# Rotations' matrix exponential: degree twelve with three squarings in place of a Taylor series with five

**Profiler page.** The page is one execution under the profiler, slowest core; times in us unless marked ns, Lnnn a source line. Parts: engine busy times, 40 slices in busy tenths (PEclk is TensorE's granted clock), DMA queues, the critical chain, the costliest instruction groups (busy, mean ns, idle before and its releaser), DMA issues.

```text
span 145.5 us, 2581 instructions; the slowest of 8 cores (144.2 to 145.5 us)
## 1 busy us (share of the span) xinstructions
PE 134.2 (92%) x830; PEld 113.7 (78%) x830; DVE 110.2 (76%) x281; ACT 73.0 (50%) x169; POOL 80.6 (55%) x87
## 2 busy tenths in 40 slices
PE   6978689999999999999999999999999999989920
PEld 2567459887889888888888999888888899969910
DVE  6286767998977857899969832969999721999783
ACT  3048734576652566452544516455635349827610
POOL 7403995859349828999854633467774661000260
PEclk9999999999999999999999999999999999999996
DMA  4989998930000000000000000000000000000001
GB/s 147 199 105 201 384 341 220 274 163 17 5 0 0 2 2 0 5 0 0 0 5 0 0 0 0 7 0 0 0 0 0 0 5 2 0 0 7 0 0 36
DMA packets 3625, 7.73 MB, mean 53 GB/s; under 512 B 790, under 2 KB 1308, under 8 KB 3612
## 3 DMA queue, kind: packets, MB, share of 16 engines
q1 hardware_dynamic: 3612, 7.57, 18.9%
HBM read 7.44 MB, written 0.13 MB: 52 GB/s over the span
## 4 chain that ended last, share of the span: by engine, by line
PE 75%; DVE 11%; DMA 7%; issue 2%; SPq 1%; ACT 1%; POOL 1%; DVEq 0%; ACTq 0%; POOLq 0%
DMA consts<-in_consts 7%; PE ps L955 6%; PE ps L967 6%; PE ps L957 5%; PE ps L956 5%; PE ps L958 5%; PE ps L980 5%; PE ps L983 5%; PE ps L981 5%; PE ps L930 5%; PE ps L1054 5%; PE ps L931 5%; PE ps L1016 3%; PE ps L1010 3%; PE ps L989 2%
## 5 line engine op out<-in xcount | busy, mean ns | idle before, releaser
L352 POOL TENSOR_TENSOR probs_lo<-probs,probs_hi 128x512 fp32r<-128x512 f32 (+3 forms) x40 | 47.8, 1195 | 34.3 <-ACT probs_hi L528 29.0
L524 ACT ACTIVATE probs<-ps 128x512 f32<-128x512 f32 (+3 forms) x40 | 21.4, 534 | 48.0 <-PE ps L967 48.0
L657 DVE TENSOR_TENSOR prob_sums<-prob_sums,probs 128x512 f32<-128x512 f32 (+3 forms) x33 | 30.6, 928 | 5.6 <-ACT probs L524 4.7
L528 ACT ACTIVATE probs_hi<-ps 128x512 fp32r<-128x512 f32 (+3 forms) x40 | 21.2, 530 | 0.0
L609 DVE TENSOR_REDUCE part_max<-ps 128x1 f32<-128x512 f32 x24 | 15.4, 685 | 6.0 <-PE ps L931 5.8
L980 PE MATMUL ps<-probs_hi,xr_hi 128*128 128x512 f32 (+3 forms) x40 | 16.1, 403 | 0.0
L930 PE MATMUL ps<-xt_hi,a_hi 128*128 128x512 f32 (+3 forms) x40 | 14.8, 376 | 1.0 <-DVE part_max L609 0.4
L955 PE MATMUL ps<-a_hi,xt_hi 128*128 128x512 f32 (+3 forms) x40 | 15.7, 393 | 0.0
L967 PE MATMUL ps<-q_hi_max,pos_lo 68*128 68x512 f32 (+6 forms) x40 | 15.3, 382 | 0.0
L957 PE MATMUL ps<-a_hi,xt_lo 128*128 128x512 f32 (+3 forms) x40 | 14.6, 366 | 0.0
L983 PE MATMUL ps<-probs_lo,xr_hi 128*128 128x512 f32 (+3 forms) x40 | 14.6, 366 | 0.0
(11 more groups left out here) (196 smaller groups left out, 287.9 us busy)
## 6 DMA issues: line engine op xcount, KB each, us to landing
keys<-in_keys SPq DMA_DIRECT2D x4, 512.0 KB, 10.2
w_ffn<-in_ew SPq DMA_DIRECT2D x2, 768.0 KB, 13.9
x_rows<-in_x_rows SPq DMA_DIRECT2D x4, 256.0 KB, 11.5
query_side<-in_query_side SPq DMA_DIRECT2D x1, 512.0 KB, 3.8
w_ffn<-in_aw SPq DMA_DIRECT2D x2, 256.0 KB, 9.2
wq_rest<-in_wq_rest SPq DMA_DIRECT2D x1, 256.0 KB, 4.1
wk<-in_wk SPq DMA_DIRECT2D x1, 256.0 KB, 5.2
gens<-in_gens SPq DMA_DIRECT2D x1, 256.0 KB, 12.5
```

What stands on the lines that cost most here:

```text
L352: pool.tensor_tensor(dst, src, high, ALU.subtract).then_inc(S[signal], 1)
L657: dve.tensor_tensor(sums, sums, new, ALU.add).then_inc(S["sums_added"], 1)
```

**Starting point.**

| | before |
|---|---|
| time, median of 3 runs | 147.33 us (147.33 to 149.17) |
| time of the profiled execution | 147.23 us |
| its span, slowest core (all: 144.2 to 145.5) | 145.5 us |
| TensorE matmul busy | 134.2 us (92%) |
| VectorE busy | 110.2 us (76%) |
| GpSimd busy | 80.6 us (55%) |
| ScalarE busy | 73.0 us (50%) |
| chain that ended last, by engine | PE 75%, DVE 11%, DMA 7% |

**Computes.**

```python
def _rotate(x, gens):                       # gens: 4 antisymmetric 128x128 matrices
    for i in range(NROT):
        x = x @ expm(gens[i])
    return x
...
probs = jax.nn.softmax(scores, axis=-1)     # causal attention, 8 heads, 2048 tokens
attn = jnp.einsum('bhts,bhsd->bhtd', probs, v)
...
x = _layernorm(x + _L0_attn_ref(x, Wqkv, Wo))
xn = _layernorm(x, ln_g, ln_b)
abel = gelu(xn @ aw1 + ab1) @ aw2 + ab2
nonabel = _rotate(_moe(xn, ...), gens)
gate = sigmoid(concatenate([abel, nonabel]) @ gc_w + gc_b)
x = _layernorm(x + x + abel * (1.0 - gate) + nonabel * gate)
```

**Modification.** The Taylor series of degree eight on gens/32, followed by five squarings, gives way to a polynomial of degree twelve on gens/8, followed by three squarings. The polynomial is built from the matrix, its square and its cube: four combinations of these are begun from the square in PSUM (pieces 6 and 7) and completed from the cube in PSUM (pieces 8 and 9); two further products, the sixth and the twelfth degree, join them. Of the seventeen steps fourteen are left, and they lie at pieces 5, 6, 8, 10, 11, 13, 14 and 15 to 21; the last step stays at piece 21. VectorE makes the combinations; the additions to the softmax sums of pieces 6, 7 and 9 go from VectorE to GpSimd; the four rows of the causal mask, which GpSimd makes after its part of pieces 12, 13, 15 and 16, are made after pieces 13, 15, 16 and 18.

```diff
-SQUARINGS = 5
-SERIES = ((1 / 720, 1 / 5040), (1 / 24, 1 / 120), (1 / 2, 1 / 6))
-LAST_TERM = 1 / 40320
-STEP_TURN, STEP_SQUARE, STEP_TURN_SQUARE, STEP_SERIES = 0, 1, 2, 3
-STEP_ROUNDS = STEP_SERIES + len(SERIES)
+SQUARINGS = 3
...
+B1 = (-0.01860232051462055322, -0.00500702322573317730, -0.57342012296052226390, -0.13339969394389205970)
+B2 = (4.60000000000000000000, 0.99287510353848683614, -0.13244556105279963884, 0.00172990000000000000)
+B3 = (0.21169311829980944294, 0.15822438471572672537, 0.16563516943672741501, 0.01078627793157924250)
+B4 = (0.0, -0.13181061013830184015, -0.02027855540589259079, -0.00675951846863086359)
+B0 = tuple(one + B3[0] * two for one, two in zip(B1, B2))
+PARTS = (B4, B3, B2, B0)
+FOURTH, THIRD, SECOND, LINEAR = range(len(PARTS))
+STEP_TURN, STEP_SQUARE, STEP_CUBE, STEP_TURN_FOURTH, STEP_SIXTH, STEP_TURN_SECOND, STEP_TWELFTH = range(7)
+STEP_ROUNDS = 7
 STEP_PRODUCTS = STEP_ROUNDS + 2 * SQUARINGS + 1
...
-LOW_SIDE_AT, SERIES_AT, OUT_WEIGHTS_AT, FIRST_STEP_AT = 3, 4, 4, 5
-STEP_AT = {FIRST_STEP_AT + k: k for k in range(STEP_PRODUCTS)}
-GATE_COLUMN_AT = FIRST_STEP_AT + STEP_PRODUCTS
+LOW_SIDE_AT, OUT_WEIGHTS_AT, SCALED_AT = 3, 4, 4
+PIECE_OF = (5, 6, 8, 10, 11, 13, 14, *range(15, 15 + 2 * SQUARINGS + 1))
+STEP_AT = {n: step for step, n in enumerate(PIECE_OF)}
+BEGIN_AT = {6: (FOURTH,), 7: (THIRD, SECOND, LINEAR)}
+CUBE_AT = {8: (THIRD,), 9: (SECOND, LINEAR)}
+SECOND_AT, LINEAR_AT = 12, 13
+FIRST_STEP_AT, SQUARE_AT = PIECE_OF[STEP_TURN], PIECE_OF[STEP_SQUARE]
+GATE_COLUMN_AT = PIECE_OF[-1] + 1
 ROTATION_AT = {GATE_COLUMN_AT + 1 + k: k for k in range(NROT - 1)}
...
+GPSIMD_ADDS = (6, 7, 9)
...
-MASK_ROWS_AT = {12: 0, 13: 1, 15: 2, 16: 3}
+MASK_ROWS_AT = {13: 0, 15: 1, 16: 2, 18: 3}
...
-        series = [sb(f"series_{k}", [P, NROT, P]) for k in range(len(SERIES))]
-        e_sum, e_turn = over("e_sum", [P, NROT, P], "series_1"), over("e_turn", [P, NROT, P], "series_0")
-        series_eyes = sb("series_eyes", [P, len(SERIES), P])
-        e_last, rot = over("e_last", [P, P + 1], "series_eyes"), over("rot", [P, NROT - 1, P + 1], "gens")
+        parts = [sb(f"part_{k}", [P, NROT, P]) for k in range(len(PARTS))]
+        e_sum, e_turn = parts[LINEAR], over("e_turn", [P, NROT, P], "part_0")
+        e_last, rot = over("e_last", [P, P + 1], "gen"), over("rot", [P, NROT - 1, P + 1], "gens")
...
+        products = side[:, :, 0:PER * P]
+
+        def both(a):
+
+            return a[:].rearrange("p (s r) j -> p s (r j)", s=2)
...
-            for k, (of_one, _) in enumerate(SERIES):
-                pool.tensor_scalar(series_eyes[:, k, :], ident[:], of_one, None, ALU.mult).then_inc(S["constants_made"], 1)
...
+                if n in GPSIMD_ADDS:
+                    c = PIECES[n][0]
+                    pool.wait_ge(S["sums_added"], n)
+                    sums = by_head(prob_sums[:, c // PER_HALF, :, c % PER_HALF, :], n)
+                    pool.tensor_tensor(sums, sums, by_tile(probs[:, n % PROB_BUFS, :], n), ALU.add).then_inc(S["sums_added"], 1)
...
+                    elif step == STEP_ROUNDS:
+
+                        act.activation(e_turn[:, rs, :], turned(half), ACT.Copy, scale=B0[3] ** 2).then_inc(S["step_scalar"], 1)
                     else:
-                        into = gen2_t if step == STEP_TURN_SQUARE else e_turn
+                        into = part_t if step < STEP_ROUNDS else e_turn
                         act.activation(into[:, rs, :], turned(half), ACT.Copy).then_inc(S["step_scalar"], 1)
...
                     if step == STEP_SQUARE:
-                        dve.scalar_tensor_tensor(series[0][:, rs, :], product(half), LAST_TERM, series[0][:, rs, :],
-                                                 ALU.mult, ALU.add).then_inc(S["parts_taken"], 1)
                         dve.tensor_copy(gen2[:, rs, :], product(half)).then_inc(S["step_vector"], 1)
-                    elif step < STEP_ROUNDS - 1:
-                        k = step - STEP_SERIES + 1
-                        dve.tensor_tensor(series[k][:, rs, :], product(half), series[k][:, rs, :], ALU.add).then_inc(S["step_vector"], 1)
-                    elif step == STEP_ROUNDS - 1:
-                        dve.tensor_tensor(e_sum[:, rs, :], product(half), gen[:, rs, :], ALU.add).then_inc(S["step_vector"], 1)
+                    elif step == STEP_CUBE:
+                        dve.wait_ge(S["parts_begun"], 1)
+                        dve.scalar_tensor_tensor(parts[FOURTH][:, rs, :], parts[FOURTH][:, rs, :], B4[2] / B4[3], product(half), ALU.mult, ALU.add).then_inc(S["step_vector"], 1)
+                    elif step == STEP_SIXTH:
+
+                        dve.wait_ge(S["parts_taken"], THIRD)
+                        dve.scalar_tensor_tensor(parts[THIRD][:, rs, :], product(half), B4[3] ** 2 / B3[3], parts[THIRD][:, rs, :], ALU.mult, ALU.add).then_inc(S["sixth_taken"], 1)
+                    elif step == STEP_TWELFTH:
+                        dve.wait_ge(S["linear_ready"], 1)
+                        dve.scalar_tensor_tensor(e_sum[:, rs, :], product(half), B2[3] * B3[3] / B0[3], parts[LINEAR][:, rs, :], ALU.mult, ALU.add).then_inc(S["step_vector"], 1)
                     else:
+                        by = 2.0 * B0[3] if step == STEP_ROUNDS + 1 else 2.0
                         dve.wait_ge(S["step_vector"], taken(step - 2, half))
-                        dve.scalar_tensor_tensor(e_sum[:, rs, :], e_sum[:, rs, :], 2.0, product(half), ALU.mult, ALU.add).then_inc(S["step_vector"], 1)
+                        dve.scalar_tensor_tensor(e_sum[:, rs, :], e_sum[:, rs, :], by, product(half), ALU.mult, ALU.add).then_inc(S["step_vector"], 1)
+
+            def begin_part(k):
+
+                dve.scalar_tensor_tensor(both(parts[k]), both(gen), PARTS[k][1] / PARTS[k][2], products, ALU.mult, ALU.add).then_inc(S["parts_begun"], 1)
+
+            def take_cube(k):
+
+                dve.wait_ge(S["parts_begun"], k + 1)
+                dve.scalar_tensor_tensor(both(parts[k]), both(parts[k]), PARTS[k][2] / PARTS[k][3], products, ALU.mult, ALU.add).then_inc(S["parts_taken"], 1)
+
+            def second_part():
+
+                dve.wait_ge(S["sixth_taken"], 2)
+                dve.wait_ge(S["parts_taken"], SECOND)
+                for half in range(2):
+                    rs = of(half)
+                    dve.scalar_tensor_tensor(parts[SECOND][:, rs, :], parts[THIRD][:, rs, :], B3[3] / B2[3], parts[SECOND][:, rs, :], ALU.mult, ALU.add).then_inc(S["step_vector"], 1)
...
-                if n:
+                if n and n - 1 not in GPSIMD_ADDS:
...
-                if n == SERIES_AT:
+                if n == SCALED_AT:
                     dve.wait_ge(S["loaded_gens"], 16)
                     dve.tensor_scalar(gen[:], gens[:], 2.0 ** -SQUARINGS, None, ALU.mult).then_inc(S["generator_scaled"], 1)
-                    for k, (_, of_gen) in enumerate(SERIES):
-                        dve.scalar_tensor_tensor(series[k][:], gens[:], 2.0 ** -SQUARINGS * of_gen,
-                                                 series_eyes[:, k, :].unsqueeze(1).to_broadcast([P, NROT, P]), ALU.mult, ALU.add).then_inc(S["series_begun"], 1)
-                    dve.wait_ge(S["series_begun"], len(SERIES))
+                    dve.wait_ge(S["generator_scaled"], 1)
                 if n in STEP_AT and taker(STEP_AT[n]) == "vector":
                     step_taken(STEP_AT[n])
+                for k in BEGIN_AT.get(n, ()):
+                    begin_part(k)
+                for k in CUBE_AT.get(n, ()):
+                    take_cube(k)
+                if n == SECOND_AT:
+                    second_part()
+                if n == LINEAR_AT:
+
+                    dve.wait_ge(S["sixth_taken"], 2)
+                    dve.wait_ge(S["parts_taken"], LINEAR)
+                    dve.scalar_tensor_tensor(parts[LINEAR][:], parts[THIRD][:], (B2[0] + 2 * B3[0]) * B3[3] / B0[3], parts[LINEAR][:], ALU.mult, ALU.add).then_inc(S["linear_ready"], 1)
...
-                            of_step = gens if step == STEP_TURN else gen2 if step == STEP_TURN_SQUARE else e_sum
+                            of_step = {STEP_TURN: gens, STEP_TURN_FOURTH: parts[FOURTH], STEP_TURN_SECOND: parts[SECOND]}.get(step, e_sum)
                             last = pe.transpose(into_t, of_step[:, r, :], ident[:])
                         elif step == STEP_SQUARE:
                             last = pe.matmul(into, gen_t[:, r, :], gen[:, r, :], start=True, stop=True)
-                        elif step < STEP_ROUNDS:
-                            last = pe.matmul(into, gen2_t[:, r, :], series[step - STEP_SERIES][:, r, :], start=True, stop=True)
+                        elif step == STEP_CUBE:
+                            last = pe.matmul(into, gen_t[:, r, :], gen2[:, r, :], start=True, stop=True)
+                        elif step == STEP_SIXTH:
+                            last = pe.matmul(into, part_t[:, r, :], parts[FOURTH][:, r, :], start=True, stop=True)
+                        elif step == STEP_TWELFTH:
```

(25 more changed lines are left out.)

**Estimate beforehand.** TensorE was taken to set the pace from piece 5 to 21, with VectorE briefly taking over. Of 2.2 us of dropped steps, part was lost to VectorE's bunched work and 1.6 us kept, giving 145.7 us, range 144.5 to 147.4.

**Effect.** About level: a run takes 0.29% more time than it did.

The changed kernel takes 147.78 us (median of 21 runs), the kernel before 147.48 us (median of 21 runs): a ratio of 1.0029 with a 95% interval of 1.0015 to 1.0043. Fewer matmuls, and yet slightly slower. The medians are over all executions, the ratios leave out those counted as slow (over 1.5% above the fastest of their kernel, or with one die longer at a lower granted clock), so a ratio is not the quotient of two medians.

What follows compares the result with a forecast made beforehand.

Steps and rivals of the forecast that it cites:

- That three steps fewer free 2.2 us of TensorE, which would reach the end: Pieces 7, 9 and 12: dropping two products at 0.89 us and one turn at 0.44 us frees 2.2 us of TensorE.
- That VectorE takes over from TensorE just before 49.7 us, for 5.2 us: Before 49.7 us the chain of waits lies on VectorE for 5.2 us, from masked maxima to the e_sum a turn needs.
- That VectorE's total hardly moves while the work bunches in pieces 6 to 9: VectorE's total barely changes, but pieces 6 to 9 get nine passes, 6.8 us, instead of four, 3.0 us.
- That only part of the gain is lost to the bunching, with 1.6 us kept: Pieces 6 to 9, where VectorE already ends the wait: part of the 2.2 us is lost, 1.6 us kept.
- That GpSimd has room for the three sums: GpSimd waits 2.07 us where its sums go, one about as long as its 1.29 us subtraction, so they mostly fit.
- The strongest way to the other side: Products of pieces 8 and 10 wait for combinations, scores stall, GpSimd's sums slow VectorE: 2 us more, about 149.5 us.

**Why the prediction was wrong.**

Predicted were 145.7 us, 1.6 us faster, with a range of 144.5 to 147.4; measured is 147.78 us against 147.48, 0.3 us slower and above the range. The main cause is that TensorE, which paces these pieces, stands twice for VectorE's new combinations: 0.49 us ahead of the cube product in piece 8 and 1.63 us ahead of the turn (the transposes) in piece 10. With the same combinations merely done earlier, all three of the cube in piece 8, the second wait vanished and the kernel took 146.26 us against 147.39 us for the kernel before.

- **That three steps fewer free 2.2 us of TensorE, which would reach the end: right.** With six of VectorE's combination passes left out, and every step of TensorE kept, the kernel took 145.17 us against 147.39 us, 2.22 us less. No later stretch gives an earlier start back: with the cube's combinations all in piece 8 TensorE was 1.58 us ahead of the change at 62 us and still 1.57 us at 122 us.
- **That VectorE takes over from TensorE just before 49.7 us, for 5.2 us: true of the chain of waits, but no loss of that size.** TensorE was busy for 4.89 us of the five from 45 to 50 us. What it lost to VectorE was 0.45 us, at a turn in piece 11, and the change removed just this stand.
- **That VectorE's total hardly moves while the work bunches in pieces 6 to 9: right.** It is busy for 110.3 us, after 110.2 before. The count was off by one (thirteen passes over four matrices, not twelve, where there were five), and the price of 0.75 us too high for passes made in one instruction: three in a row took 1.86 us, about 0.6 each.
- **That only part of the gain is lost to the bunching, with 1.6 us kept: this is the step that failed.** The two waits, and the weight loads that then no longer run beside earlier matmuls, cost 2.61 us by the chain of waits. A third stand, in piece 13, adds 0.35 us, and the stand of 0.45 us in piece 11 is gone: 2.51 us in all, against the 0.6 us allowed. That leaves a loss of 0.29 us, and the profiles show 0.28. No row gave the 0.6 us; the loss was sized by comparing amounts of work, passes added against sums removed. What counts is when the last pass that TensorE waits for ends. The 1.88 us saved in piece 4 couldn't be spent on the combinations, since they need the square: VectorE idles for 1.01 and 1.16 us near there instead. And two of the three passes that the turn of piece 10 waits for stand behind masked maxima and a sum, although VectorE had idled 1.04 us just before these. That there is such a wait could be read from the diff: the turn waits for all three cube combinations, two of which come last in VectorE's piece 9.
- **That GpSimd has room for the three sums: right.** With them back on VectorE the wait at piece 8 grew from 0.49 to 1.58 us and the kernel took 150.12 us, and 148.60 us in the one execution of four in which no core lost part of its clock. The later mask rows held nothing up either: the last of them ends at 76.6 us, and TensorE stays busy through the stretch from 60 to 122 us.
- **The strongest way to the other side named the mechanism,** products and scores waiting in order behind bunched combinations, with 2 us on top of the time before. The waits came at the size that eats the gain and 0.3 us more; GpSimd's sums were not what ate the gain, as moving them back to VectorE made the kernel slower.

The turn of piece 10 reads only the fourth-degree combination, which VectorE had finished by 43.2 us; the passes that it waits for concern the other three. They read the cube's product from the two PSUM banks into which the turn writes, at other columns. The Trainium skill, in "PSUM — Partial Sum Buffer", section "PSUM bank collisions raise a hardware error", says that TensorE writing a bank while VectorE reads it is an error even at disjoint columns. No run here shows that, and the turn without this wait was not tried; what the runs show is that the wait can be met in time by ordering VectorE's work, since with the passes in piece 8 the turn followed without a wait.

What stays open is whether a mere reordering can remove the 0.5 us wait at piece 8 and the 0.35 us at piece 13: the first was seen to go with six passes left out, and the second stayed in that run too.

**What to carry to other kernels.**

When work moves from the engine that paces a stretch to another, don't compare totals: write down, for each wait of the pacing engine, which instruction of the other ends it and what stands ahead of that instruction in its queue. Time that is freed before an input exists is worth nothing, and a gap just ahead of a wait is worth filling: here moving two passes, 1.27 us of work, into a gap of 1.04 us took 1.5 us from the time. A saved product counts fully only if the engine doesn't come to stand, since a stand also unhides the next weight load.

**What the runs showed of the hardware.**

- After a wait, the first group of eight matmul passes took 1.16 us of the chain in place of 0.89, and a group of four transposes 0.66 in place of 0.44: 0.2 to 0.3 us for each stand, beyond the wait. Such a stand can hide: for two turns (piece 11 of the kernel before, piece 13 of the change) the weight loads waited 0.25 and 0.46 us for VectorE, and TensorE idled for only 0.12 and 0.02 us, but the transposes then took 0.77 us in place of 0.44.
- A stand can cost the clock. With the sums on VectorE, core 4 had no matmul for 1.58 us and its granted clock then fell from 1.00 to 0.50, the lower of the two levels (1.2 GHz), until about 47 us. Its product took 1.95 us where core 0, after an equal wait of 1.58 us, took 1.16 us with the clock at 1.00. The change's waits of up to 1.65 us left the clock of all cores at 1.00 in the profiled execution. The Trainium skill, in "TensorE: Matmul & The Clock Gate", section "What's actually happening", describes a gate with these two levels that goes by how busy the engine has been; the rows agree with it. Of eight cores with stands of 1.55 to 1.58 us, one lost the clock here and seven kept it.
- VectorE's passes with one operand in PSUM ran at about 0.6 us for 512 columns (39.64 to 41.5 us) while GpSimd made a sum (40.18 to 41.46 us). An addition of VectorE with all operands in SBUF was held up by GpSimd instead: the one of 256 columns, at about 49 us, ended 0.29 us after the end of GpSimd's subtractions beside it (one, or two in a row in the last case), in the kernel before (50.61 and 50.32 us), in the change (50.42 and 50.13 us) and with six passes left out (50.68 and 50.39 us), and so took 0.72, 1.33 and 2.12 us. The sum ahead of the stand in piece 13, of only 128 columns, took 1.31 us (54.68 to 55.99 us) beside a subtraction of GpSimd that ended at 55.84 us. The Trainium skill, in "SBUF — State Buffer", section "SBUF: two separate sides", says that GpSimd and a VectorE instruction with two inputs in SBUF exclude each other from a shared pair of ports, each for a whole instruction; these rows agree.
